# A graph-network message kernel: the three-component dot product is summed by two row additions in place of one strided sum

## What was changed

The sum over the three components is no longer one `tensor_reduce` that walks `dot` with the component innermost. The first two components are added in place in `dot` right behind the scalar product; the third is added to that, into `prod`, where the sum stood. Each addition has 2 x 32 elements a partition. A new semaphore `dot_added` orders the second behind the first. The vector product, whose end frees `G`, comes behind the first addition.

```diff
                 if h:
                     op.then_inc(idx_free, 1)
+                take(dve, dot_done)
+                nc.vector.tensor_tensor(dot[:, h, :, 0, :], dot[:, h, :, 0, :], dot[:, h, :, 1, :], ALU.add
+                                        ).then_inc(dot_added, 1)
                 nc.vector.tensor_tensor(prod[:, n, :, 1:4, S:MID], gv,
                                         wts[:, n, :, 0:1, S:MID].to_broadcast([P, 2, 3, V]), ALU.mult
                                         ).then_inc(g_free, 1)
-                take(dve, dot_done)
-                nc.vector.tensor_reduce(prod[:, n, :, 0, S:MID], dot[:, h].rearrange("p j c u -> p j u c"),
-                                        AX.X, ALU.add).then_inc(prod_ready, 1)
+                take(dve, dot_added)
+                nc.vector.tensor_tensor(prod[:, n, :, 0, S:MID], dot[:, h, :, 0, :], dot[:, h, :, 2, :], ALU.add
+                                        ).then_inc(prod_ready, 1)
```

More of the change, by code:

```diff
@@ L197, in gnn_kernel @@
         dot_done = sem("dot_done")
+        dot_added = sem("dot_added")
         prod_ready = sem("prod_ready")
```

## The computation

```python
weight = jax.nn.silu(edge_length_embedded @ W_fc1) @ W_fc2   # w0, w1: 64, w2, w3: 32
e_s, e_v = edge_attr[:, :1], edge_attr[:, 1:]
mid0a = w0 * gs * e_s
mid0b = w3 * (jnp.einsum('euc,ec->eu', gv, e_v) / SQRT3)      # the dot product
mid1a = w1[:, :, None] * gs[:, :, None] * e_v[:, None, :]
mid1b = w2[:, :, None] * gv * e_s[:, :, None]
edge_feat = jnp.concatenate([mid0a, mid0b, mid1a.reshape(-1, 3 * S), mid1b.reshape(-1, 3 * V)], axis=-1)
agg = jax.ops.segment_sum(edge_feat, edge_dst, num_segments=n) / np.sqrt(NUM_NEIGHBORS)
```

## Baseline

| | |
|---|---|
| median of three runs | 2438.11 us (2437.45 to 2439.94) |
| the profiled execution, its own time | 2440.08 us |
| span of the profile | 2438.2 us |
| PE busy | 2242.7 us (92%) |
| VectorE busy | 1743.7 us (72%) |
| ScalarE busy | 1889.3 us (77%) |
| GpSimd busy | 1611.9 us (66%) |
| the strided sum, L703 | 286.4 us in 784 instructions, mean 365 ns |
| PE's longest waits, 300 to 2300 us | L778 43.1 us in 43, L846 35.4 us in 52, L801 12.3 us in 25 |

### One profiled run, no edit

How to read it: one execution, slowest core, us unless ns; L and a number is a source line. 1 busy time by engine, 2 the same in 40 slices (tenths; PEclk the granted TensorE clock), 3 DMA queues, 4 the chain that set the end, 5 groups by cost and what they waited for, 6 DMA issues and landing times. The chain is left out here.

```text
span 2438.2 us, 64845 instructions
## 1 busy us (share of the span) xinstructions
PE 2242.7 (92%) x9333; PEld 1506.2 (62%) x9334; DVE 1743.7 (72%) x4971; ACT 1889.3 (77%) x7078; POOL 1611.9 (66%) x1583
## 2 busy tenths in 40 slices
PE   5669999999999999999999999999999999999987
PEld 5666666666666666666566666666666565656655
DVE  7757777777777777777777777777777676667765
ACT  3558888888888888888788777778777777777765
POOL 0017777777777777777777766777666666656663
PEclk8889999999999999999999999999999999999999
DMA  4332332333333333333323323232332222322322
GB/s 132 99 102 66 70 69 67 69 71 69 71 73 69 73 71 71 72 75 69 71 68 70 71 69 71 69 72 69 73 70 67 67 68 69 72 64 69 70 64 51
DMA packets 253513, 176.30 MB, mean 72 GB/s; under 512 B 148589, under 2 KB 224065, under 8 KB 253488
## 3 DMA queue, kind: packets, MB, share of 16 engines
q0 software_dynamic: 75264, 128.55, 21.8%
q1 hardware_dynamic: 148934, 31.15, 6.6%
q10 hardware_dynamic: 29290, 16.31, 2.3%
HBM read 159.78 MB, written 16.05 MB: 72 GB/s over the span
## 5 line engine op out<-in xcount | busy, mean ns | idle before, releaser
L387 POOL DMA_INDIRECT G<-x_table,idx x1568 | 1608.2, 1026 | 801.1 <-POOLq L216 417.1
L456 ACT ACTIVATE work<-bank_b,attr 128x96 f32<-128x96 f32 x6272 | 1530.1, 361 | 448.2 <-ACTq L216 422.7
L846 PE MATMUL bank_c<-work 128*128 128x384 f32 x3136 | 1170.8, 493 | 47.4 <-PEq L216 35.7
L846 PEld LDWEIGHTS bank_c<-work 128*128 128x128 f32 x3136 | 567.4, 190 | 487.2 <-issue 321.8
L778 PEld LDWEIGHTS bank_b<-wfc,hid 128*128 128x128 f32 x3144 | 544.8, 190 | 280.3 <-issue 114.8
L778 PE MATMUL bank_b<-wfc,hid 128*128 128x192 f32 x3144 | 646.5, 328 | 60.6 <-PEq L216 59.8
L695 DVE TENSOR_TENSOR work<-work,G 128x512 f32<-128x512 f32 x784 | 536.6, 684 | 0.0
L694 DVE TENSOR_TENSOR dot<-G,work 128x192 f32<-128x192 f32 x784 | 279.7, 357 | 300.7 <-DVEq L216 283.2
L687 DVE TENSOR_TENSOR work<-iota_f,rel 128x256 f32<-128x256 f32 x784 | 330.0, 421 | 211.6 <-DVEq L216 197.8
L774 PE MATMUL bank_a<-lens,wfc 128*128 128x512 f32 x790 | 405.1, 595 | 4.4 <-PEq L216 4.4
L703 DVE TENSOR_REDUCE work<-dot 128x64 f32<-128x192 f32 x784 | 286.4, 365 | 0.0
(11 more groups left out here) (77 smaller groups left out, 684.0 us busy)
## 6 DMA issues: line engine op xcount, KB each, us to landing
G<-x_table,idx POOLq DMA_INDIRECT x1568
lens<-in_len_T SPq DMA_DIRECT2D x395, 20.0 KB
xin<-in_x SPq DMA_DIRECT2D x14, 560.0 KB, 5.4
x_table<-nodes SPq DMA_DIRECT2D x14, 560.0 KB, 4.4
xw<-in_x ACTq DMA_DIRECT2D x98, 80.0 KB
out<-outs ACTq DMA_DIRECT2D x97, 80.0 KB
idx<-in_src_q SPq DMA_DIRECT2D x396, 2.0 KB
attr<-in_attr_q SPq DMA_DIRECT2D x394, 8.0 KB
```

The source lines that it names most:

```text
L387: pool.indirect_dma_start(out=G[:, n, j, :], out_offset=None, in_=x1, in_offset=bass.IndirectOffsetOnAxis(ap=idx[:, s, h * 2 + j:h * 2 + j ...
L456: op = nc.scalar.activation(wts[:, r, j, c, :], bank_b[h][:, col:col + MID], ACT.Copy, scale=attr[:, s, 2 * h + j, c:c + 1])
L846: op = nc.tensor.matmul(bank_c[:, bass.ds(q, 1), 0:FEAT].rearrange("p o f -> p (o f)"), hot[:, n, j, :], prod[:, n, j].rearrange("p c f -> ...
```

## Measured

Slower: a run takes 5.2% more time than it did.

The changed kernel took 2566.07 us (median of 4 runs, 2564.74 to 2568.64) against 2439.03 us of the kernel before on the same chip: a ratio of 1.052, with an interval of 1.0506 to 1.0533. That is 127 us more, 0.16 us for each of the 784 pairs. The profiled execution of the changed kernel has a span of 2565.0 us.

What follows compares the result with a forecast made beforehand. The prediction took TensorE to bound the main loop; VectorE's issue balanced at 0.28 us per pair and the result came at the same moment, leaving one or two us likely at window changes: 2438.5 us, range 2432 to 2446 us.

Steps and rivals of the forecast that it cites:

- the additions cost the engine no more than the sum: VectorE's issue per pair: two additions at 2 x 0.14 = 0.28 us replace the strided sum's 0.28 us, nothing won or lost.
- VectorE's busy time would stay where it is: VectorE over the whole kernel: busy time, overlaps counted once, should stay near where it is.
- the later release of the gathered rows: Gathered rows are freed 0.14 us later per pair; the ring of four pairs should take that up.
- the first addition has ended well before the second: Between the two additions on VectorE: the new semaphore should not be waited for; result ready after 0.64 us against 0.63 before.
- The strongest way to the other side: VectorE's sequencer or fetch at window changes: 0.08 us a crossing and pair, about 2446 us; slower by over 0.2%: chance 0.22.
- a small shift would not be seen: Handover to TensorE: the sum ended at 1223.65 us, TensorE took up its pair 0.71 us later, hiding a small shift.
- 0.05 us a pair for two pairs: At the 97 window changes: 97 x 2 x 0.05 = 10 us at the most, more likely one or two.

## Looking back

### Why the prediction was wrong

**The main cause.** The change lets VectorE's sequencer wait for the end of an instruction that runs behind the long product, in place of one that ends while the long product runs. The wait is an instruction of the sequencer. In the trace of the change it passes 0.04 us after the first addition has ended, in each of the 784 pairs, and nothing behind it starts earlier. So the loop's branch, the load of the next word, which tells the branches what to do (0.3 us in the trace), and the next pair's waits all come later. Before, 1.1 us of arithmetic was still to run when the wait passed (1312.0 to 1313.1 us), which hid most of them; in the change 0.4 us is left (1310.2 to 1310.6 us). The number that shows it: with both additions and every semaphore instruction kept, but the second addition waiting for the dot product's terms and not for the first addition (whose result it leaves out, so that component 0 is missing from the sum), the kernel took 2446.8 us, against 2566.07 us for the change and 2439.65 us for the kernel before. The wait is worth 119 of the 126 us.

**What held.** That the additions cost the engine no more than the sum, two starts of 0.14 us against one of 0.28 us, was right, and so was that VectorE's busy time would stay where it is (1724.8 against 1743.7 us). That the later release of the gathered rows would be taken up by the ring held too, to within the 7 us (0.3%) that the version with the early wait keeps over the kernel before; those 7 us were not split up further.

**The step that failed** was that the first addition has ended well before the second, so that the new semaphore would not be waited for. That is true of the engine: no idle time stands before the second addition. It is not true of the sequencer, which had passed the pair's first wait at 1309.5 us and stood at the second until 1310.2 us. The prediction had asked whether the addition was late for the engine, not whether the wait was late for the instructions behind it. In the trace of the change the load of the next word began 1.4 us behind the start of the long product, before the change 0.7 us behind it.

The Trainium skill, in "Advanced Engine Details and Errata", section Sequencer Loop, describes this division: an engine instruction is pushed into a queue, where it waits for its semaphores, while a control instruction starts executing in the sequencer's ucode, and other engine instructions can be read and queued meanwhile. The traces agree as far as they show it: before the change the load of the word, which stands behind the strided sum in the program, began at 1312.6 us, ahead of the sum at 1312.74 us. Whether an engine instruction behind a wait with a decrement is queued while it waits, no run here shows; in the change the second addition started 0.14 to 0.19 us after the wait ahead of it had passed.

**The strongest way to the other side** that the prediction named was that the short additions with their own semaphore instruction would cost the sequencer more than 0.14 us, or that a longer loop body is fetched worse, for 8 us together. It named the right part, the sequencer. But neither the number of instructions nor the length of the body is what cost: moving the first addition one place back, behind the vector product, with no instruction more or less, took the kernel to 2772.54 us, and leaving the strided sum alone but letting it wait for the long product took the kernel before to 2504.02 us, from 2439.65 us.

**Slack read from the wrong figure.** The prediction held that a small shift would not be seen, as the sum ended 0.71 us before TensorE took up the pair, and as VectorE was busy 350 of 500 us. Busy time leaves out the sequencer, and the 0.71 us came from one pair, the fourth behind a window change, before whose `dot` VectorE had stood 1.94 us (1222.14 us). Pairs are not alike. At a window change, where the destinations pass to the next 128 nodes (97 times), one one-hot follows the other by about 6.4 us in both kernels, and behind it the kernel before catches up. The one-hots behind one window change, first in the kernel before, then in the change:

```profile
1304.77 0.43 DVE L687 TENSOR_TENSOR work<-iota_f,rel 128x256 f32<-128x256 f32 x1 [0.81 <-DVEq L216]
...
1306.53 0.42 DVE L687 TENSOR_TENSOR work<-iota_f,rel 128x256 f32<-128x256 f32 x1
...
1308.87 0.43 DVE L687 TENSOR_TENSOR work<-iota_f,rel 128x256 f32<-128x256 f32 x1 [0.51 <-DVEq L216]
...
1310.67 0.41 DVE L687 TENSOR_TENSOR work<-iota_f,rel 128x256 f32<-128x256 f32 x1
```

```profile
1303.51 0.42 DVE L688 TENSOR_TENSOR work<-iota_f,rel 128x256 f32<-128x256 f32 x1 [0.28 <-DVEq L217]
...
1306.61 0.42 DVE L688 TENSOR_TENSOR work<-iota_f,rel 128x256 f32<-128x256 f32 x1 [1.27 <-DVEq L217]
...
1308.78 0.42 DVE L688 TENSOR_TENSOR work<-iota_f,rel 128x256 f32<-128x256 f32 x1 [0.27 <-DVEq L217]
...
1311.45 0.42 DVE L688 TENSOR_TENSOR work<-iota_f,rel 128x256 f32<-128x256 f32 x1 [0.83 <-DVEq L217]
```

Three pairs took 5.90 us before (1304.77 to 1310.67) and 7.94 us in the change (1303.51 to 1311.45). In the change VectorE's own sequencer ended an idle time before each one-hot: 1.27 us where the loop closes and the word is loaded, 0.83 us where only the word is loaded, 0.27 us where there is only a branch. The distances from one one-hot to the next, over the whole of both traces, tell where the time went (the differences add up to 128 us, where the spans differ by 126.8 us):

| distance from a pair's one-hot to the next | number | mean before, us | mean in the change, us | difference in all, us |
|---|---|---|---|---|
| with a window change in it | 97 | 6.46 | 6.42 | -5 |
| the first three behind one | 291 | 1.99 | 2.53 | +155 |
| the fourth behind one | 78 | 3.21 | 2.59 | -49 |
| later ones | 238 | 2.44 | 2.53 | +21 |
| ahead of the first window change | 79 | 2.72 | 2.80 | +6 |

So the loss arises behind the window changes, where the kernel before ran ahead at 1.99 us a pair until it had caught up and had to wait (the fourth pair, 3.21 us); the change goes at about 2.5 us throughout, with VectorE, at 67% busy, at the limit of its own sequencer. The prediction had looked at the window changes too, but put 0.05 us a pair for two pairs at each of them, 10 us at the most; the traces show 0.53 us a pair for three pairs, 155 us, of which 49 us come back in the fourth.

**Two other forecasts that missed** reckoned with one mean pace of 2.37 us a pair for TensorE: 2441 to 2480 us was expected of the strided sum with the later wait and 2437 to 2460 us of the first addition ahead of the long product, and 2504.02 and 2503.41 us were measured. The same split of their traces against the kernel before gives +117 and +85 us for the first three pairs behind the window changes, -50 and -23 us for the fourth, and +1 and +4 us for the later ones: in the mean pace the catching up was hidden.

**What stays open.** The split is read from the traces; no run changed the number of window changes. What makes up the 7 us of the version with the early wait was not tested.

### What to carry to other kernels

A wait for the engine's own earlier instruction can cost nothing on the engine and still be dear: ask what stands behind it in the sequencer's stream (branches, register loads, the next tile's waits) and whether a long instruction is still running when it passes. Such a wait is best satisfied while the longest instruction runs; splitting one instruction into two dependent ones adds a wait that cannot pass before the first has ended. An engine's slack in a loop with branches is the time in which its stream waits for another engine, not one minus its busy share; the name of its own sequencer beside an idle time does not tell, as a wait for another engine, a branch and a load all stand under it. And slack is asked for stretch by stretch: a mean pace hides the pairs that have none, here those behind a window change.

### What was not expected of the hardware

- The strided sum was no slower than plain rows: 128x192 elements read with the component innermost, summed in 0.28 us from start to start (365 ns in the record), against 2 x 0.14 us for two additions of 64 elements.
- An engine at 67% busy set the pace, and from there the kernel's time followed the moment of one wait closely: 0.27 us later a pair, 206 us more over 784 pairs (0.26 us each).
- Loading one word of SBUF into a register took VectorE's sequencer 0.30 us; where the loop also closes, 1.27 us passed idle on the engine (one-hot at 1306.61 us of the change).
